# Accumulating the expert outputs in a DRAM scratch tensor that is copied to the output at the end, with part of TensorE's issue order changed

**Trace summary.** One profiled execution on the slowest core, in us unless ns is written; L12 is line 12 of the kernel. 1 busy time (PEld: TensorE's weight loads), 2 busy tenths in 40 slices (PEclk: granted clock), 3 DMA queues, 4 the chain that ended last, 5 costly groups with the idle time before them and its releaser, 6 DMA issues.

```text
span 3742.2 us, 103750 instructions
## 1 busy us (share of the span) xinstructions
PE 3479.5 (93%) x34976; PEld 2975.3 (80%) x34976; DVE 2895.1 (77%) x10920; ACT 2708.7 (72%) x8224; POOL 2263.2 (60%) x4063
## 2 busy tenths in 40 slices
PE   4479999999999999999999999999789999999997
PEld 2269999999999999999999999999656666666664
DVE  4459999999999999999999999999834444444442
ACT  1148888888888888888888888888545555555543
POOL 0026666666666666666666666666546666566665
PEclk8689999999999999999999999999999999999999
DMA  6583221212121121212121121211032333333322
GB/s 205 201 296 111 46 45 38 53 37 54 37 51 40 42 49 37 53 37 54 37 49 42 38 52 37 54 37 29 16 57 53 57 60 54 56 59 60 55 46 37
DMA packets 208593, 230.89 MB, mean 62 GB/s; under 512 B 44041, under 2 KB 188218, under 8 KB 204538
## 3 DMA queue, kind: packets, MB, share of 16 engines
q1 hardware_dynamic: 154874, 185.84, 19.0%
q0 software_dynamic: 53248, 39.07, 7.2%
HBM read 151.57 MB, written 77.97 MB: 61 GB/s over the span
## 4 chain that ended last, share of the span: by engine, by line
PE 48%; DVE 17%; POOL 15%; issue 11%; ACT 4%; DMA 3%; SPq 1%; POOLq 1%; ACTq 0%; DVEq 0%
PE banks L642 10%; POOL out L1367 8%; PE banks L598 8%; PE banks L580 6%; PE banks L606 4%; PE banks L626 3%; PE banks L619 3%; PE banks L737 3%; PE banks L534 3%; DVE L L1002 3%; DVE PT L1010 2%; DVE banks L988 2%; PE banks L629 2%; PE banks L621 2%; DVE L L999 1%
## 5 line engine op out<-in xcount | busy, mean ns | idle before, releaser
L1280 POOL TENSOR_SCALAR P<-P,rinv,nreg 98x98 f32<-98x98 f32 (+1 forms) x1536 | 835.9, 552 | 616.1 <-DVE rinv L1027 609.7
L1367 POOL DMA_INDIRECT out<-stream,desti x320 | 524.7, 1640 | 346.7 <-issue 332.0
L844 ACT ACTIVATE P<-banks,nm 98x98 f32<-98x98 f32 (+1 forms) x1536 | 572.0, 378 | 167.4 <-DVE nm L988 160.4
L642 PE MATMUL banks<-wo,OT 128*98 128x192 f16 x6912 | 634.0, 246 | 5.2 <-DVE OT L1172 4.8
L598 PE MATMUL banks<-XT,L 128*98 128x98 f16 (+1 forms) x7680 | 627.3, 228 | 1.5 <-DVE L L1002 1.1
L642 PEld LDWEIGHTS banks<-wo,OT 128*98 128x98 f16 x6912 | 609.1, 125 | 20.8 <-DVE OT L1172 6.5
L825 ACT ACTIVATE L<-xT,q 128x196 f16<-128x196 f32 x1536 | 617.7, 452 | 9.3
L534 PE MATMUL banks<-zT,w13t 128*128 128x490 f16 x2560 | 573.0, 371 | 18.4 <-DVE w2t L970 11.5
L580 PE MATMUL banks<-wtok,X 96*98 96x192 f32 x2048 | 544.0, 374 | 0.7 <-DVE hbuf L1071 0.7
L1192 DVE TENSOR_TENSOR raw<-banks,raw 128x490 f32<-128x490 f32 x256 | 171.1, 668 | 479.0 <-ACT raw L885 472.8
L598 PEld LDWEIGHTS banks<-XT,L 128*98 128x98 f16 x7680 | 517.5, 125 | 2.6 <-DVE L L1002 2.4
(11 more groups left out here) (194 smaller groups left out, 6535.2 us busy)
## 6 DMA issues: line engine op xcount, KB each, us to landing
X<-x SPq DMA_DIRECT2D x384, 189.0 KB, 4.4
stream<-L_attn_wte SPq DMA_DIRECT2D x28, 1344.0 KB, 7.9
BUF<-empty SPq DMA_DIRECT2D x64, 375.2 KB
rows<-BUF SPq DMA_DIRECT2D x64, 375.2 KB
out<-hout SPq DMA_DIRECT2D x64, 147.0 KB
r<-L_ffn_w SPq DMA_DIRECT2D x64, 96.0 KB
out<-stream,desti POOLq DMA_INDIRECT x320, 3.4
BUF<-zrow,sloti POOLq DMA_INDIRECT x256, 2.6
```

The costliest lines, as they stand in the source:

```text
L642: mm = pe.matmul(o, OT[:, p, op, k, R * half:R * half + R], wo[:, wp, 3 * q + k, :], start=(q == 0 and half == 0 and k == 0 and (op, wp) = ...
L844: sc.activation(P[:, h % 4, cols], banks[0:R, h % 2, cols], ACT.Exp, bias=nm[:, h % 2, half:half + 1], scale=-1.0, accum_out=sums[:, h % 4 ...
L1280: po.tensor_scalar(P[:, h % 4, cols], P[:, h % 4, cols], rinv[:, h % 4, half:half + 1], nreg[:, half:half + 1], ALU.mult, ALU.mult).then_i ...
L1367: po.indirect_dma_start(res, bass.IndirectOffsetOnAxis(ap=desti[:, pc, m, :], axis=0), yout[:, pc, m, :], None, bounds_check=N - 1, oob_is ...
```

**Starting point.**

- median of 3 runs: 3744.36 us (3744.04 to 3744.99)
- the profiled execution: 3744.04 us, span 3742.2 us
- busy: TensorE matmul, weight load: 3479.5 us (93%), 2975.3 us (80%)
- busy: VectorE, ScalarE, GpSimd: 2895.1 us (77%), 2708.7 us (72%), 2263.2 us (60%)
- mean granted clock of TensorE: 0.977
- moved by DMA: 230.89 MB, mean 62 GB/s

**Computes.**

```python
h = tok(x, W, b)                                  # (64, 196, 192), 12544 tokens
h = h + attn(_layernorm(h, axis=-1), ...)         # 12 heads, causal, values xn - mean(wte), then W_o
h = h + ffn(_layernorm(h, axis=-1), gate_w, w13, w2, norm_w)

# ffn: N = 12544 tokens, E = 8 experts, TOP_K = 2, cap = ceil(1.25 * 2 * N / 8) = 3920
probs = softmax(xf @ gate_w.T); top_p, top_i = top_k(probs, 2); w = top_p / sum(top_p)
pos   = place of each choice within its expert; keep = pos < cap
buf   = the rows of xf by expert and place, (8, 3920, 192), empty places 0
z     = rmsnorm(2 * buf) * norm_w
y     = buf + (silu(z @ w1.T) * (z @ w3.T)) @ w2.T      # hidden 512
out   = sum over the two choices of w * keep * y[slot]
```

**Change tried.** Three edits. (1) Where the residual and the experts' rows went to the output, they go to a new DRAM tensor `SUM` of 12544 + 490 rows; at the end, after the last scatter has landed, eight DMAs copy its first 12544 rows to the output, and the kernel waits for them. (2) The bounds check of the scatter into `SUM` now allows the rows of empty slots, which fall into the 490 rows behind the tokens. (3) In TensorE's program the transposes of `xf` move from slot 11 to slot 10, and within a slot `project` now comes ahead of `tok`, and both ahead of the transposes of `xf`.

```diff
--- before.py
+++ after.py
@@ -97,7 +97,7 @@
 
 
 
-        res = out.rearrange("b t e -> (b t) e")
+        SUM = nc.dram_tensor("SUM", (N + CHUNK, E), F32).ap()
         BUF = nc.dram_tensor("BUF", (SLOTS, ROW), F32).ap()
 
 
@@ -299,6 +299,7 @@
         meta_step = sem("meta_step")
         meta_ready = sem("meta_ready")
         y_out = [sem(f"y_out{i}") for i in range(2)]
+        out_done = sem("out_done")
 
         block = ctx.enter_context(nc.Block())
 
@@ -445,7 +446,7 @@
                 if prev2:
                     a = at.shift(-2)
                     wait_first(sp, hout_done, 2 * (a.t + 1))
-                    sp.dma_start(res[bass.ds(a.t * TOK, TOK), :].rearrange("(h p) e -> p h e", p=R),
+                    sp.dma_start(SUM[bass.ds(a.t * TOK, TOK), :].rearrange("(h p) e -> p h e", p=R),
                                  hout[:, a.par]).then_inc(hout_out[a.par], 16)
 
             over_steps(sp, step)
@@ -472,6 +473,13 @@
 
             for p in (0, 1):
                 sp.wait_ge(y_out[p], 80 * (CHUNKS // 2))
+            pieces = 8
+            rows_out = out.rearrange("b t e -> (b t) e")
+            for k in range(pieces):
+                part = slice(k * N // pieces, (k + 1) * N // pieces)
+                sp.dma_start(rows_out[part, :].rearrange("(q r) e -> q (r e)", q=16),
+                             SUM[part, :].rearrange("(q r) e -> q (r e)", q=16)).then_inc(out_done, 16)
+            sp.wait_ge(out_done, 16 * pieces)
 
 
         @block.tensor
@@ -668,7 +676,23 @@
                                 c = ab * TOK + half * R
                                 mm = pe.transpose(pSTG[:, c:c + R], xn[:, half, 128 * ab:128 * ab + 128], id32[0:R, 0:R])
                         mm.then_inc(xtp_done, 1)
-                    if prev and s == 11:
+                    q = (s - 7) // 2
+                    if s % 2 and (main if q >= 0 else prev):
+                        project(at.shift(q // PAIRS), q % PAIRS)
+                    if nxt and s < 4:
+                        tok(at.shift(1), s)
+                    if nxt and s > 4 and not (isinstance(at.t, int) and at.t + 2 >= IMAGES):
+                        tok(at.shift(2), s)
+                    if prev2 and s == 5:
+
+                        a = at.shift(-2)
+                        pe.wait_ge(both_done, a.t + 1)
+                        pe.matmul(pSTG[0:R, CU:CU + 8], before[:], both[:, 0, :], start=True, stop=True)
+                        pe.matmul(pSTG[0:R, CU + 8:CU + 16], before[:], both[:, 1, :], start=True, stop=False)
+                        pe.matmul(pSTG[0:R, CU + 8:CU + 16], ones16[:], both[:, 0, :], start=False, stop=True)
+                        pe.matmul(pSTG[0:R, CU + 16:CU + 24], ones16[:], both[:, 0, :], start=True, stop=False)
+                        pe.matmul(pSTG[0:R, CU + 16:CU + 24], ones16[:], both[:, 1, :], start=False, stop=True).then_inc(cu_done, 1)
+                    if prev and s == 10:
                         a = at.shift(-1)
                         pe.wait_ge(xf_done, 2 * (a.t + 1))
                         if nxt:
@@ -681,22 +705,6 @@
                             c = TOK + half * R
                             mm = pe.transpose(pSTG[0:64, c:c + R], xf[:, a.par, half, 128:E], id32[0:R, 0:R])
                         mm.then_inc(ftp_done, 1)
-                    if nxt and s < 4:
-                        tok(at.shift(1), s)
-                    if nxt and s > 4 and not (isinstance(at.t, int) and at.t + 2 >= IMAGES):
-                        tok(at.shift(2), s)
-                    q = (s - 7) // 2
-                    if s % 2 and (main if q >= 0 else prev):
-                        project(at.shift(q // PAIRS), q % PAIRS)
-                    if prev2 and s == 5:
-
-                        a = at.shift(-2)
-                        pe.wait_ge(both_done, a.t + 1)
-                        pe.matmul(pSTG[0:R, CU:CU + 8], before[:], both[:, 0, :], start=True, stop=True)
-                        pe.matmul(pSTG[0:R, CU + 8:CU + 16], before[:], both[:, 1, :], start=True, stop=False)
-                        pe.matmul(pSTG[0:R, CU + 8:CU + 16], ones16[:], both[:, 0, :], start=False, stop=True)
-                        pe.matmul(pSTG[0:R, CU + 16:CU + 24], ones16[:], both[:, 0, :], start=True, stop=False)
-                        pe.matmul(pSTG[0:R, CU + 16:CU + 24], ones16[:], both[:, 1, :], start=False, stop=True).then_inc(cu_done, 1)
                     if prev2 and s == 0:
                         a = at.shift(-2)
                         pe.wait_ge(xfT_done, 2 * (a.t + 1))
@@ -1364,8 +1372,8 @@
 
                 wait_first(po, y_out[1 - pc], 40 * (c + pc))
                 for m in range(5):
-                    po.indirect_dma_start(res, bass.IndirectOffsetOnAxis(ap=desti[:, pc, m, :], axis=0), yout[:, pc, m, :], None,
-                                          bounds_check=N - 1, oob_is_err=False, compute_op=ALU.add).then_inc(y_out[pc], 16)
+                    po.indirect_dma_start(SUM, bass.IndirectOffsetOnAxis(ap=desti[:, pc, m, :], axis=0), yout[:, pc, m, :], None,
+                                          bounds_check=N + CHUNK - 1, oob_is_err=True, compute_op=ALU.add).then_inc(y_out[pc], 16)
                 if nxt is not None:
                     meta(c + 1, 1 - pc)
```

**Outcome.** Change in run time: +2.3%.

The changed kernel takes 3831.7 us (median of 4 runs, 3829.3 to 3832.5) against 3744.7 us: a ratio of 1.023, 95% interval 1.021 to 1.025, or 87 us slower. The profiled execution of the changed kernel took 3825.8 us, 6 us less than that median; it has a span of 3824.0 us, 81.8 us more than that of the kernel before.

What follows compares the result with a forecast made beforehand. TensorE (busy 1154 of 1160 us) was taken to pace the attention stage, GpSimd to close the expert loop, and the final copy to lie wholly on the path: 3744.4 + 8 + 45 = 3797 us, range 3772 to 3825.

Steps and rivals of the forecast that it cites:

- The step that TensorE stalls 0.4 us per image at slot 10: Attention stage, slot 10: transposes of `xf` wait for VectorE's `XT`; partly absorbed in existing waits, +8 us over 62 images.
- The step that `project` right after the scores would find `OT` ready in most slots: Attention stage: at slot 11 `OT` lands at 1035.41, scores end at 1035.36; no separate cost added.
- The step that the copy takes 42 us, with 3 us to the landing, +45 us: After the last scatter: 9.63 MB copied without overlap, 28 to 56 us, taken as 42, plus about 3 to last landing.
- The step that the scatters of the empty rows cost nothing, +0: Expert stage: scatters also writing empty slots' rows cost the same to issue, and landings are not waited for; +0.
- The other side: Attention stage: earlier transposes and projections relieve ScalarE and VectorE by over 0.9 us per image, giving 3742 us; faster 0.03.

**Why the prediction was wrong.**

The kernel became 87 us slower, 3831.7 us, where 3797 us with a range up to 3825 us was forecast. The direction was right; the sum missed because the reordering of TensorE's program was taken for 8 us and is worth 56 or 57.

**The main cause.** Two thirds of the loss come from two places in TensorE's reordered program, one third from the copy. Put back one at a time against the kernel before, the three parts cost +31 us (accumulation tensor and final copy alone, 3779.1 against 3747.9 us), +27 us (the transposes of `xf` in slot 10 alone, 3775.2 us) and +30 us (`project` ahead of `tok` alone, 3777.9 us). Their sum of 88 us is, within the spread of the runs, the 87 us of the whole change, so they hardly act on each other. In both places TensorE, which was busy 1154 of 1160 us in this stage, now stands waiting once per image: at the transposes 0.53 us for VectorE's `XT`, and 0.47 us for `PT` and `OT`, which came late because the last patch-embedding matmul (`tok`) of an image had been put behind `project`.

**The step that TensorE stalls 0.4 us per image at slot 10, of which part falls into waits it has anyway, +8 us: mechanism right, size wrong.** The prediction compared the end of TensorE's `tok` matmuls with the end of VectorE's `XT` subtraction and found 0.4 us. The trace of the changed kernel shows 0.52 us: the transposes start 0.15 us after the subtraction has ended, a hand-over that the prediction left out. And little of it was absorbed: 0.53 us x 62 images is 33 us, and the measured cost is 27 us. The prediction's own 0.4 us at full size would have been 24 us; the discount to 8 us had no row behind it. That the standing time itself is the cost, and not the later place of the work behind it, is shown by a kernel with the transposes in slot 10 and one `tok` step of 0.44 us moved in front of them from slot 11: the wait fell from 0.53 to 0.16 us per image and the time to 3744.8 us (ratio 1.0002, 0.9992 to 1.0011), with the same matmuls in all.

**The step that `project` right after the scores would find `OT` ready in most slots, and so adds nothing: this one failed.** `project` multiplies `OT` with `W_o`. The step asked only what `project` itself waits for, and from one slot. The cost lies in what waits for `tok`, which `project` had pushed back. In slot 3 stands the last `tok` matmul of an image, and ScalarE's next copy of the pixels `X` waits for it. Behind `project`, whose 18 matmuls last 1.65 us, it came late: ScalarE stood 0.9 us at that copy, once per image. ScalarE takes its instructions in program order, so what stood behind the copy was late too: VectorE waited 0.6 us for `L` (an operand of the scores), then TensorE 0.22 us for `PT` (the turned attention weights) and 0.25 us for `OT`. The Trainium skill says the same of the order ("ScalarE/VectorE/GpSimdE queues are strict FIFO", PSUM — Partial Sum Buffer, section Engine vs sequencer instructions). By that rule a late producer delays all behind the first instruction that needs it, and the trace agrees: three engines wait in turn, and their four waits end within 4 us (1026.17 to 1030.06 us). TensorE's 0.47 us x 62 images is 29 us, and the cost is 30 us. With `project` ahead of `tok` in slots 1, 5, 7, 9 and 11 but not in 3, the kernel took 3743.9 us (ratio 0.9998, 0.9989 to 1.0008), so the 30 us need the swap in slot 3. A first explanation, that `project` in slot 5 had lost the `tok` matmuls that used to hide the wait for `OT`, fell as the whole cause with that run: slot 5 was still reordered there and cost nothing. As a part of it, it stays open: the 0.25 us for `OT` are waited for in slot 5, where `tok` first would put 1.34 us of other matmuls ahead of them, and no kernel with the swap in slot 3 only was run.

**The step that the copy takes 42 us, with 3 us to the landing, +45 us: right place, too much.** The final copy moves 9.63 MB from the accumulation tensor to the output with nothing beside it. Its two bounds were 28 us, if a copied byte counts once in the rate of 344 GB/s, and 56 us, if twice. It counts once, at a rate a tenth lower: during the copy the profile shows 309 GB/s at a DMA share of 0.99, and 9.63 MB at that rate are 31 us; the first of the eight copies was issued 33 us before the end of the span. From the last scatter's start to the end of the span the kernel with the copy alone needed 37.3 us against 7.2 us, 30 us more, and its time was 31 us longer. The middle between two accounts is neither of them. The Trainium skill (DMA: Bandwidth & Descriptors, section Latency and other measured facts) gives 207 GB/s per direction for copies of tiles of 128 partitions x 16 KiB between HBM tensors whose rows lie 512 KiB apart. The sum by that figure would be 9.63 MB / 207 GB/s = 47 us, an estimate from that page; the eight copies here, of 1176 KB each and laid out in 16 contiguous pieces, moved 309 GB/s, and the measurement decides.

**The step that the scatters of the empty rows cost nothing, +0: right.** The rows were really moved: the execution moved 245.29 MB where it had moved 230.89 MB, and only 9.63 of the 14.4 MB more are the copy. The median scatter took 1578 ns in both kernels, and with the copy alone the stretch from first to last scatter lasted 987.9 us against 987.3 us. The whole change showed 990.2 us there; the 2.9 us have not been traced to a cause.

**The other side**, that the new order relieves ScalarE and VectorE by 0.9 us per image, did not come about. In 2100 us of the attention stage ScalarE's wait for VectorE's `nm`, the shift of the softmax, did fall, from 131 to 85 us, but its wait for the turned `P` rose from 32 to 91 us, and the 50 us for `tok` were new; in all its waits grew from 203 to 266 us.

The two errors had opposite signs. The copy was put 14 us too high and the reordering about 50 us too low, so the total misses by only 35 us, by luck, and hides a larger miss in the part that matters.

**What to carry to other kernels.**

Before moving work in a program whose engines are balanced within a few per cent, look at both ends of each move: what the moved piece waits for where it now stands, and which engine waits for the piece that it pushed back, and what stands behind that wait in the other engine's order. Where the pace-setting engine is busy 99% of a stage, start from each new wait at full size times its count, with the hand-over added: here 33 us by that sum cost 27, and 29 us cost 30. It is a first figure and not a law: a weight load's new wait of 0.33 us per image cost nothing here, while another wait of that size went away. A wait that can't be avoided can be filled: the cure here was to take one independent step from the next slot and put it in front of the wait, or to leave the one producer that others wait for ahead of `project` in its slot.

**What the runs showed of the hardware.**

- A VectorE result reached waiting TensorE matmuls 0.15 us after its end: 1010.12 to 1010.27 us in slot 10 of the changed kernel, and 1037.43 to 1037.58 us with the transposes behind the turn. At `project` in slot 5 of the changed kernel it was 0.06 us, from the end of the `OT` subtraction at 1030.00 (start 1029.65, 0.35 us) to 1030.06 us.
- A copy from DRAM to DRAM by 8 DMAs of 1176 KB moved 309 GB/s with the 16 DMA engines busy 99%, each byte counted once. The heaviest stretch in the kernel before, a mix of loads and of stores of empty rows (49 of them of 375.2 KB, about 18 of 28 MB), ran at 296 GB/s with a share of 0.86. Per full share that is 312 against 344 GB/s: a copied byte cost a tenth more than a byte of that mix, not twice as much.
- The scatters with accumulation took GpSimd 1578 ns in the median for 98 rows, whether rows outside the bounds were dropped or allowed and written.
